# Work moved between engines in the opening of a fused attention and FFN kernel, and its last output part in two halves

### Which function is being tuned?

```python
xn = layernorm(x)
pooled = xn.mean(axis=1)
gl = pooled @ gate_w + gate_b  # (+ a modulation term)
wts = topk_sparse(softmax(gl), 8)
arg = einsum('hmwc,pc->hmwp', freqs, pos_kern) + phases[..., None]
kern = einsum('bhm,hmp->bhp', wts, einsum('hmw,hmwp->hmp', amps, sin(arg)))
scores = causal(ALPHA * step(kern) * window + qm + km + MIX * qc @ kc.T / sqrt(CR))
h = layernorm(xn + (softmax(scores) @ v) @ out_w + out_b, ln1_g, ln1_b)
s = layernorm(h + gelu(h @ ffn_w1 + ffn_b1) @ ffn_w2 + ffn_b2, ln2_g, ln2_b)
hq = silu(fp4(xn) @ fp4(w_gate).T) * (fp4(xn) @ fp4(w_up).T)
out = x + s * silu(fp4(hq) @ fp4(w_down).T)
```

### What does the change do?

1. Phases: ScalarE adds the rounding constant while it reads the phase from PSUM (new step `rnd`); VectorE does one combined pass, which yields the negated fraction, and the sine takes the negated scale.
2. FP4 rounding of the weights: the subtraction of the rounding constant goes from VectorE (`wr`) to GpSimd (`wm.*.1`), with a second scratch tile for it, so that the halves no longer share one.
3. The scratch of the top-k chain lies in other tiles; the wait of ScalarE's copies of `xqT` on that chain is gone. One wait for all clears on VectorE moves to their users.
4. Tail: layer norms, transposes, bias, product and store in two halves of two tiles; x for the last sum is loaded early into another tile.
5. The step lists of the head and of the end are ordered anew on all engines; in the head the row maxima (`mx`) of batch 0 stand further ahead. The loop's lists stay.

```diff
@@ order of VectorE, head (an excerpt)
-            pro:v.0 pre:st.8 pre:st.9 pre:cp.8 pre:st.10 pre:cp.9 pre:wr.0 pre:fr.11 pre:fr.12 pre:st.11 pre:st.12
-            pre:fr.13 pre:ws.1 pre:fr.14 pre:st.13 pre:cp.10 pre:cp.11 pre:cp.12 pre:wr.1 pro:v.1 pro:mx.0.0.0
...
-            pro:mx.0.2.0 pre:poolT pre:ws.2 pre:modT pro:mx.0.2.1 pro:mx.0.2.2 pre:peak pro:mx.0.2.3 pro:mx.0.2.4
-            pre:topk pro:mx.0.3.0 pre:fr.15 pro:mx.0.3.1 pre:kw pre:wr.2 pro:mx.0.3.2 pro:mx.0.3.3 pro:mx.0.3.4
+            pro:mx.0.2.2 pro:mx.0.2.3 pro:mx.0.2.4 pro:mx.0.3.0 pro:mx.0.3.1 pre:cp.11 pre:st.12 pre:st.13 pre:st.14
+            pre:cp.12 pre:st.15 pre:cp.13 pro:mx.0.3.2 pro:mx.0.3.3 pro:mx.0.3.4 pre:cp.14 pre:cp.15 pro:mfin.0 pre:mr
+            pre:wr.1 pre:pooled pre:fr.15 pre:poolT first:mx.1.0.0 pre:modT pre:peak first:mx.1.0.1 pre:topk pro:xr
+            pre:kw pre:ws.2 first:mx.1.0.2 first:mx.1.0.3 first:norm pro:xr2 pre:wr.2 first:mx.1.0.4 first:mx.1.1.0
...
@@ order of VectorE, end (its last steps)
-            last:ctxt.3 last:hr.3 tail:out.0 tail:out.1 tail:ln1 tail:lnc1 tail:lnb1 last:dn.3 tail:f2.0 tail:f2.1
-            tail:f2.2 tail:f2.3 tail:ln2 tail:lnc2 tail:lnb2
+            last:ctxt.2 last:ctxt.3 tail:out.0 tail:ln1.0 tail:out.1 tail:lnc1.0 tail:lnb1.0 tail:ln1.1 tail:lnc1.1
+            last:dn.3 tail:lnb1.1 tail:f2.0 tail:f2.1 tail:ln2.0 tail:lnc2.0 tail:lnb2.0 tail:f2.2 tail:f2.3
+            tail:ln2.1 tail:lnc2.1 tail:lnb2.1
...
@@ prologue_vector, fr
-                dve.wait_ge(L["arg"], h + 1)
-                if h >= NX:
-                    dve.wait_ge(L["frac"], h - NX + 1)
-                v.tensor_scalar(spare[:, h % NX, :], arg(h), ROUND, -ROUND, ALU.add, ALU.add).then_inc(L["rnd"], 1)
                 dve.wait_ge(L["rnd"], h + 1)
-                v.tensor_tensor(sins[:, h, :], arg(h), spare[:, h % NX, :], ALU.subtract).then_inc(L["frac"], 1)
+                v.scalar_tensor_tensor(sins[:, h, :], spare[:, h % NX, :], ROUND, arg(h), ALU.subtract, ALU.subtract
+                                       ).then_inc(L["frac"], 1)
@@ prologue_scalar
+            if k == "rnd":
+                h = s[1]
+                act.wait_ge(L["arg"], h + 1)
+                if h >= NX:
+                    act.wait_ge(L["frac"], h - NX + 1)
+                elif h == 0:
+                    act.wait_ge(L["zero"], N_MEMSETS)
+                af(spare[:, h % NX, :], arg(h), ACT.Identity, bias=round_c[:, 0:1]).then_inc(L["rnd"], 1)
...
-                af(sins[:, h, :], sins[:, h, :], ACT.Sin, scale=TWO_PI).then_inc(L["sin"], 1)
+                af(sins[:, h, :], sins[:, h, :], ACT.Sin, scale=-TWO_PI).then_inc(L["sin"], 1)
@@ prologue_vector, wr
-                    z, m = wz[i][:, a * WH:(a + 1) * WH], wm
+                    z, m = wz[i][:, a * WH:(a + 1) * WH], wm[a]
...
                     link(v.tensor_tensor(z, z, m, ALU.add), "wq", n + 3)
-                    link(v.tensor_tensor(z, z, m, ALU.subtract), "wq", n + 4)
@@ gpsimd, wm
                 pool.wait_ge(L["wq"], QN * i + (QN if a else 5))
+                if a:
+                    for n in range(2):
+                        zn = wz[i][:, n * WH:(n + 1) * WH]
+                        g.tensor_tensor(zn, zn, wm[n], ALU.subtract).then_inc(L["wpool"], 1)
+                    pool.wait_ge(L["wpool"], WP * i + 3)
@@ scratch
-        wm = slots[:, 2 * WN:2 * WN + WH]
+        wm = [slots[:, 2 * WN:2 * WN + WH], hqT[:]]
...
-        small = xqT[0:B].rearrange("p k s -> p (k s)")
+        small = tokens(y2[0:B])
...
-        top8 = hqT[0:B, 0:H * 8].rearrange("p (h k) -> p h k", k=8)
+        top8 = slots[0:B, 2 * WN + WH:2 * WN + WH + H * 8].rearrange("p (h k) -> p h k", k=8)
@@ tail, tokens of a layer norm and the last product
+            def tokens_of(i, s):
+
+                if which == "tail":
+                    return 2 * i + s[1], range(2 * s[1], 2 * s[1] + 2)
+                return i, range(T)
...
-                    inc(g.tensor_tensor(y2[:], y2[:], gs_old[:], ALU.mult), "g_mulg")
-                    E["g_mulg"].wait(pool, b - 1)
+                    inc(g.tensor_tensor(y2[:, tt, :], y2[:, tt, :], gs_old[:, tt, :], ALU.mult), "g_mulg")
+                    E["g_mulg"].wait(pool, b - 1, hf)
                     d_xr.wait(pool, b - 1)
-                    inc(g.tensor_tensor(y2[:], y2[:], hY[:], ALU.add), "g_fin")
+                    inc(g.tensor_tensor(y2[:, tt, :], y2[:, tt, :], x[:, tt, :], ALU.add), "g_fin")
```

More of the change, by code:

```diff
@@ L75 @@
         sync="""
[L76 to L80, removed]
+            pre:px.0 pre:waves pre:px.1 pre:px.2 pre:ld.w_proj pre:px.3 pro:xload pre:px.4 pre:px.5 pre:px.6 pre:px.7
@@ L81 @@
+            pre:ld.w_gate pre:ld.w_v pre:ld.basis pre:ld.c0 pre:px.8 pre:ld.c1 pre:ones pre:px.9 pro:splitio pre:px.10
+            pre:px.11 pro:load.0 pre:px.12 pre:px.13 pre:px.14 pre:px.15 pro:load.1 pre:ld.c2 pre:ld.w_rest pre:rz
+            first:xload pro:mio.0 pre:rows first:T.0 first:T.1 first:splitio first:T.2 first:T.3 first:mio.1 first:T.4
+            first:load.0 first:T.5 first:T.6 first:T.7 first:mio.0
         """,
         gpsimd="""
-            pre:ones pre:half pre:iota pre:rs.0 pre:rs.1 pre:rs.2 pre:rs.3 pre:rs.4 pro:projm.0 pre:rs.5 pre:rs.6
@@ L84 @@
[L84 to L88, removed]
+            pre:iota pre:half pre:rs.0 pre:rs.1 pre:rs.2 pre:rs.3 pre:rs.4 pre:rs.5 pre:rs.6 pre:ones pro:projm.0
@@ new lines @@
+            pre:rs.7 pro:projm.1 pro:projm.2 pre:wm.0.0 pre:rs.8 pre:rs.9 pre:rs.10 pre:rs.11 pre:wm.0.1 pre:wm.1.0
+            pre:rs.12 pre:rs.13 pre:rs.14 pre:rs.15 pre:wm.1.1 pro:xq first:xnb pre:wm.2.0 pre:wm.2.1 pro:xr first:xq
+            first:projm.0 first:xr first:projm.1 first:projm.2 first:mul.0 first:mul.1 first:mul.2 first:hq.0
+            first:mul.3 first:hr.0 first:hq.1 first:mul.4 first:hq.2 first:mul.5 first:hr.1 first:hr.2 first:mul.6
+            first:mul.7 first:hq.3 first:hr.3
@@ L101 @@
[L101 to L110, removed]
@@ L111 @@
-            first:mx.0.2.3 first:mx.0.2.4 first:muld.7.0 first:mx.0.3.0 first:mx.0.3.1 first:muld.7.1 first:hr.3
-            first:mx.0.3.2 first:v.1 first:dn.2 first:mx.0.3.3 first:ctxt.1 first:mx.0.3.4 first:ctxt.2 first:mfin.0
-            first:ctxt.3 first:dn.3
+            pre:zero pre:st.0 pre:cp.0 pre:st.1 pre:cp.1 pre:st.2 pre:fr.0 pre:fr.1 pre:cp.2 pre:st.3 pre:fr.2
+            pre:cp.3 pre:fr.3 pro:norm pre:st.4 pre:fr.4 pre:st.5 pre:fr.5 pre:st.6 pre:cp.4 pre:st.7 pro:proj.0
+            pre:fr.6 pre:fr.7 pre:fr.8 pre:cp.5 pre:cp.6 pre:fr.9 pro:xq pro:proj.1 pre:fr.10 pro:proj.2 pre:ws.0
@@ L122 @@
[L122 to L131, removed]
@@ L137 @@
[L137 to L141, removed]
+            pre:arg.0 pre:sum.0 pre:sum.1 pre:arg.1 pre:arg.2 pre:arg.3 pre:arg.4 pre:arg.5 pre:sum.2 pre:sum.3
@@ L142 @@
+            first:sc.6.4 first:pv.2 first:sc.6.5 first:mx.0.2.0 first:sc.7.0 first:sc.7.1 first:tr.1.0 first:mx.0.2.1
+            first:sc.7.2 first:sc.7.3 first:mx.0.2.2 first:tr.1.1 first:mx.0.2.3 first:sc.7.4 first:sc.7.5
+            first:tr.2.0 first:tr.2.1 first:mx.0.2.4 first:mx.0.3.0 first:dn.1 first:mx.0.3.1 first:pv.3
+            first:mx.0.3.2 first:ctxt.2 first:mx.0.3.3 first:dn.2 first:mx.0.3.4 first:tr.3.0 first:tr.3.1
+            first:ctxt.3 first:mT.0 first:dn.3
         """,
@@ L159 @@
+            first:tr.3.1 first:mT.0 first:dn.3
         """,
@@ L203 @@
             last:T.0 last:load.1 last:T.1 last:T.2 last:T.3 last:mio.1 last:T.4 last:T.5 last:T.6 last:T.7 last:fin
-            tail:fin
+            tail:xr tail:fin.0 tail:fin.1
         """,
         gpsimd="""
-            last:ln1 last:lnb1 last:hq.0 last:hr.0 last:mul.0 last:hq.1 last:hr.1 last:mul.1 last:mul.2 last:xnb
-            last:mul.3 last:hq.2 last:mul.4 last:hr.2 last:mul.5 last:hq.3 last:ln2 last:mul.6 last:mul.7 last:fin
-            last:hr.3 tail:ln1 tail:lnb1 tail:ln2 tail:fin
+            last:ln1 last:mul.0 last:hq.0 last:hr.0 last:xnb last:mul.1 last:lnb1 last:hq.1 last:hr.1 last:mul.2
@@ L210 @@
+            last:mul.3 last:hq.2 last:mul.4 last:hr.2 last:mul.5 last:hq.3 last:mul.6 last:mul.7 last:ln2 last:fin
+            last:hr.3 tail:ln1.0 tail:ln1.1 tail:lnb1.0 tail:lnb1.1 tail:ln2.0 tail:fin.0 tail:ln2.1 tail:fin.1
         """,
         vector="""
-            last:silu.0.0 last:out.0 last:muld.0.0 last:out.1 last:ln1 last:silu.0.1 last:lnc1 last:mx.1.0.0
-            last:mx.1.0.1 last:muld.0.1 last:lnb1 last:silu.1.0 last:muld.1.0 last:mx.1.0.2 last:hq.0 last:mx.1.0.3
-            last:mx.1.0.4 last:hr.0 last:muld.1.1 last:mx.1.1.0 last:mx.1.1.1 last:silu.1.1 last:mx.1.1.2
@@ L220 @@
[L220 to L222 removed]
+            last:silu.0.0 last:muld.0.0 last:out.0 last:out.1 last:ln1 last:silu.0.1 last:lnc1 last:muld.0.1
+            last:mx.1.0.0 last:lnb1 last:silu.1.0 last:muld.1.0 last:mx.1.0.1 last:mx.1.0.2 last:hq.0 last:silu.1.1
@@ L239 @@
```

(71 more changed lines are left out.)

205 lines of the change are left out of this document (115 added, 90 removed).

### What did one profiled run look like?

The page is one execution under the profiler, slowest core; times in us unless marked ns, Lnnn a source line. Parts: engine busy times, 40 slices in busy tenths (PEclk is TensorE's granted clock), DMA queues, the critical chain, the costliest instruction groups (busy, mean ns, idle before and its releaser), DMA issues.

```text
span 1954.7 us, 42010 instructions
## 1 busy us (share of the span) xinstructions
PE 1822.8 (93%) x12700; PEld 1311.1 (67%) x12700; DVE 1607.3 (82%) x5214; ACT 890.2 (46%) x1816; POOL 1090.0 (56%) x788
## 2 busy tenths in 40 slices
PE   8578899999999999999999999999999999999986
PEld 3134667676777767676776777676776767677765
DVE  7979888888889978888888978888888978888662
ACT  2024454454535454444635454453645454453532
POOL 3324647474656646564665646554665746565561
PEclk8669999999999999999999999999999999999998
DMA  4523233232322223222222323232223323232110
GB/s 148 169 91 90 63 88 104 74 103 65 97 78 82 74 74 110 81 85 73 92 71 87 90 73 107 73 96 73 78 73 99 91 73 107 62 104 77 34 55 22
DMA packets 136514, 165.45 MB, mean 85 GB/s; under 512 B 17693, under 2 KB 98590, under 8 KB 136388
## 3 DMA queue, kind: packets, MB, share of 16 engines
q1 hardware_dynamic: 136394, 164.29, 29.0%
HBM read 127.85 MB, written 36.41 MB: 84 GB/s over the span
## 4 chain that ended last, share of the span: by engine, by line
PE 55%; DVE 22%; issue 15%; ACT 3%; DMA 2%; SPq 1%; POOL 1%; DVEq 1%; ACTq 0%; POOLq 0%
PE ps L736 11%; PE ps L745 9%; PE ps L686 7%; PE ps L703 4%; PE ps L609 3%; PE ps L582 3%; PE ps L718 3%; DVE nmax L1001 3%; PE ps L643 3%; PE ps L659 2%; DVE ps L1001 2%; PE ps L639 2%; DVE st L923 2%; PE ps L596 2%; DVE slot L1068 1%
## 5 line engine op out<-in xcount | busy, mean ns | idle before, releaser
L1139 POOL TENSOR_TENSOR Pr<-Pr,Tz 128x768 f32<-128x768 f32 (+2 forms) x384 | 478.4, 1274 | 227.9 <-ACT Pr L809 225.4
L1001 DVE CUSTOM_DVE_ANT_0 ps<-ps,future 128x512 f32<-128x512 f32 (+3 forms) x1024 | 474.5, 516 | 52.4 <-issue 52.0
L809 ACT ACTIVATE Pr<-ps 128x384 f32<-128x384 f32 x512 | 243.0, 489 | 361.6 <-PE ps L643 359.4
L736 PE MATMUL ps<-catT,w 128*128 128x256 f32 x1024 | 237.3, 380 | 0.7 <-ACT catT L874 0.7
L609 PE MATMUL ps<-KS,QS 108*128 108x512 bf16 (+3 forms) x1024 | 217.5, 304 | 21.2 <-DVE nmax L1001 14.1
L745 PE MATMUL ps<-w,gT 128*128 128x256 f32 x1024 | 233.0, 381 | 0.9 <-ACT gT L885 0.9
L1031 DVE SCALAR_TENSOR_TENSOR Pr<-ps,Tz 128x512 f32<-128x512 f32 x256 | 175.1, 684 | 61.5 <-ACT ps L798 39.7
L798 ACT ACTIVATE ps<-ps 128x512 f32<-128x512 f32 x256 | 150.5, 588 | 134.0 <-PE ps L639 131.8
L745 PEld LDWEIGHTS ps<-w,gT 128*128 128x128 f32 x1024 | 190.9, 190 | 25.8 <-ACT gT L885 1.3
L736 PEld LDWEIGHTS ps<-catT,w 128*128 128x128 f32 x1024 | 189.9, 190 | 26.5 <-ACT catT L874 1.0
L703 PE MATMUL ps<-wdT,hqT 128*128 128x256 f32 x768 | 181.6, 387 | 0.7 <-ACT hqT L850 0.7
(11 more groups left out here) (213 smaller groups left out, 3212.0 us busy)
## 6 DMA issues: line engine op xcount, KB each, us to landing
Tz<-kernel_rows SPq DMA_DIRECT2D x128, 512.0 KB, 3.8
KS<-k_parts SPq DMA_DIRECT2D x32, 384.0 KB
QS<-q_parts SPq DMA_DIRECT2D x64, 192.0 KB
hY<-in_x SPq DMA_DIRECT2D x20, 512.0 KB, 4.8
xn<-in_x SPq DMA_DIRECT2D x16, 512.0 KB, 3.5
out<-y SPq DMA_DIRECT2D x16, 512.0 KB, 3.0
q_parts<-q_sp SPq DMA_DIRECT2D x16, 384.0 KB, 3.2
k_parts<-k_sp SPq DMA_DIRECT2D x16, 384.0 KB, 2.4
```

The lines of the kernel that those rows point to most:

```text
L736: ins = mm(dst[:, i * n:(i + 1) * n], w1[:, c, f * P:(f + 1) * P], catT[:, c, hf * n:(hf + 1) * n], start=c == 0, stop=c == KD - 1)
L809: inc(af(Pr[:, p % 4, e, at:at + wd], src[:, 0:wd], ACT.Exp), "a_exp")
L1001: ins = v.tensor_tensor_reduce(o, o, future[:, S - n:S], -1.0, 3e38, ALU.add, ALU.min, nmax[:, 2 * pl + e, it:it + 1])
L1139: ins = g.tensor_tensor(a, a, Tz[:, p % 2, :, P * j:P * j + PAST[j]], ALU.mult)
```

### What were the times without the change?

| | |
|---|---|
| time, median of 3 runs | 1958.39 us (1956.42 to 1961.14) |
| profiled execution, its own time | 1956.46 us |
| its span | 1954.7 us |
| TensorE matmul busy | 1822.8 us (93%) |
| VectorE busy | 1607.3 us (82%) |
| ScalarE busy | 890.2 us (46%) |
| GpSimd busy | 1090.0 us (56%) |

### What was expected?

The prediction took VectorE to bind the opening and little else to run beside the tail's own steps, with the loop unchanged. 1958.4 us less 13 (opening) and 8 (tail) gave 1937 us, between 1924 and 1951 us.

### Did it help?

Change in run time: -0.47%.

The changed kernel took 1948.25 us (median of 13 runs, 1944.93 to 1953.96). The ratio to the kernel before is 0.9953, with a 95% interval of 0.9939 to 0.9966: faster by 0.3 to 0.6%. The forecast was 1937 us, so a little under half of the forecast gain came. The profiled execution took 1947.47 us, with a span of 1945.7 us against 1954.7 us before.

A forecast was written before the change was run, and what follows sets the result against it.

The forecast's parts named there:

- That the direction is faster: Whole kernel: faster with chance 0.88, within 0.2% with 0.07, slower with 0.05.
- The tail, 8 us: Kernel's end: the tail in halves gives 8 us, 6 behind the last matmul and 2 in front of it.
- forecast 6: Tail, behind the last matmul: 1.9 us from centre and finish, 2.3 from GpSimd passes, 1.8 from statistics and store.
- forecast 2: Tail, in front of that piece: the first transposes need only half a layer norm, worth 2 us more.
- VectorE binds the opening: Opening: VectorE binds; 16.8 us of its passes move into idle time of ScalarE and GpSimd, giving 13 us.
- The new order fills the waits of the top-k chain with maxima and wins: Opening: waits for pooled sums, top-k chain and kernel rows get filled with maxima from first batch; no own size.
- The way to the other side: Opening: hand-offs and earlier maxima delay first weight transposes and kernel rows some 15 us, giving 1965 us; slower had chance 0.05.

### Why was the prediction wrong?

The forecast was 1937 us, 21 us faster: 13 us in the opening, where VectorE hands 16.8 us of passes to ScalarE and GpSimd, and 8 us in the tail in halves. The kernel became faster by 10.1 us, to 1948.25 us. That is inside the stated 1924 to 1951 us, but by luck in part: the end gave 12.1 us instead of 8, and the 13 us of the opening did not come.

**The main cause.** All of the measured gain comes from the end, and the opening, forecast at 13 us, gave nothing. With the new end and the opening of the kernel before, the kernel took 1945.0 us against 1957.1 us, timed beside it: 12.1 us, no less than the full change gives (ratios 0.9942 [0.9928, 0.9955] and 0.9953 [0.9939, 0.9966]; as the intervals overlap, a loss by the opening is not shown by the times). In the trace of the changed kernel the loop is reached 7.4 us later (VectorE's add behind the first out projection in the loop comes at 255.9 us against 248.5 us; single traces of the same opening differ by up to 5 us), and the last batch with 5.6 us and the tail with 9.1 us win it back twice.

**That the direction is faster, with work moved to idle engines and halves in the tail:** right in the sign, by the tail.

**The tail, 8 us:** right. From its second add to the end of the span it took 43.5 us against 52.6 us, 9.1 us less. Two tiles instead of four behind the last matmul, and passes of 1.26 us instead of 2.34 us on GpSimd, took 5.3 us off that last piece (14.2 to 8.9 us from the last matmul's end, forecast 6), and the first half of the layer norm let the GELU block's first matmul start 4.1 us earlier (forecast 2). The order of the last batch's steps, for which the prediction had no term, gave 2.1 to 3.4 us more, if traces with the same time at half clock are compared: from its out projection's first add to that of the tail it took 92.3 to 93.2 us in five traces with the new lists and no half clock, and 95.8 us with the tail in halves and the old order; with 3.4 us at half clock 94.2 and 94.4 us against 96.6 us. The kernel before had 6.8 us at half clock there and took 98.9 us.

**VectorE binds the opening, so 13 of the 16.8 us come off, as the takers have idle time: the step that failed.** It has two parts.

First the size. With the same passes left out of VectorE and handed to nobody, VectorE took up the sums of all batches (the pooled step, which the top-k chain waits for) at 104.9 us instead of 111.4 us, and the first looped add came 5.4 us earlier; the kernel took 1946.6 us against 1954.6 us, or 8.0 us less (5.9 to 12.1 us by the interval of the ratio). So even with nothing to hand over the 13 us were not there. A VectorE busy for 19.3 of 20 us was bound, but only in some stretches: between 20 and 40 us it had worked 11.55 us, and from 100 to 112 us 5.78 of 12 us. What is saved in front of a wait is spent in it. Of 13.2 us less work ahead of the pooled step 6.5 us arrived there and 6.7 us went into longer waits, as that for ScalarE's copy of the queries (9.4 instead of 7.2 us) and those for TensorE's phases (5.2 instead of 3.0 us).

Then the takers, with the passes handed over and the lists of steps left as they were. VectorE's work up to 111.4 us fell from 90.07 to 80.14 us and the pooled step stayed where it was (111.8 against 111.4 us). VectorE waited 10.8 us for ScalarE's rounding instead of working, and 2.3 us for GpSimd's reciprocal roots, which now stood behind 3.6 us of subtractions. The prediction looked at whether the takers had idle time. It did not ask whether they had it at the moment the next step stood waiting. With the new end this kernel took 1942.4 us against 1945.0 us with the new end alone, and the two intervals overlap: the moves by themselves are not shown to have gained.

**The new order fills the waits of the top-k chain with maxima and wins: wrong.** The new lists put all twenty steps of row maxima of batch 0's first half ahead of the pooled step, where ten had stood. VectorE's maxima up to there, from the view of one line, first of the kernel before, then of the changed one:

```profile
L1001 DVE CUSTOM_DVE_ANT_0 ps<-ps,future x16: 326/510/723, 91.1 to 104.8; 128x512 f32<-128x512 f32 x4, 128x384 f32<-128x384 f32 x4, 128x128 f32<-128x128 f32 x4, 128x256 f32<-128x256 f32 x4
```

```profile
L1034 DVE CUSTOM_DVE_ANT_0 ps<-ps,future x32: 325/514/727, 73.7 to 104.8; 128x512 f32<-128x512 f32 x8, 128x384 f32<-128x384 f32 x8, 128x128 f32<-128x128 f32 x8, 128x256 f32<-128x256 f32 x8
```

Sixteen more, of 0.51 us and 0.14 us for the read of the result, are 10.4 us: about as much as the moved passes had freed (9.9 us, by the fall from 90.07 to 80.14 us). VectorE's work up to 111.4 us is 91.09 us, not less than before (90.07 us), and the pooled step came 1.7 us later. The maxima were then missing where they had filled waits. Busy time from 160 to 200 us (the third engine is VectorE), before and after:

```profile
160.00:200.00 40.00, 33.81 (x211) 20.43 (x212) 36.68 (x128) 16.68 (x38) 23.48 (x18) 0.96 0.41 118
```

```profile
160.00:200.00 40.00, 32.74 (x201) 18.11 (x199) 27.47 (x85) 18.93 (x41) 19.50 (x15) 0.79 0.38 109
```

VectorE is idle for 12.5 us there instead of 3.3 us, and 5.9 of the 9.2 us that it works less are maxima (9.33 against 15.20 us). With the moved work in the old lists and the new end the kernel took 1942.4 us, a ratio of 0.9923 [0.9908, 0.9938] to the kernel before, against 0.9953 [0.9939, 0.9966] with the new lists: the new lists of the opening cost about 0.3%, by intervals that only just part and were measured on two occasions.

**The way to the other side** (hand-offs and maxima move the first weight transposes and the rows of the distance term back by 15 us, to 1965 us): right in the direction, wrong in the size. The first transposes came at 150.5 us instead of 113.6 us, but the last at 160.0 instead of 157.7 us and the rows 7.0 us later, at 164.4 us, and the end paid for it.

**What holds the first batch back in the new lists** is not settled by one edit. Distance rows issued 10.3 us earlier left the kernel slower (1955.6 us), because the rounding of the third weight had to give way, and its transposes then waited 13.6 us for GpSimd; whether the late rows cost anything alone stays open. TensorE's idle 9.1 us behind blocked maxima products is not the cause: with the transposes put ahead of them the time stayed at 1948.2 us and TensorE waited 5.5 us for GpSimd instead. The late loads of x are not: with the last issued 8.5 us earlier the pooled step stayed at 113.4 us. Each wait taken away uncovered the next. GpSimd's part of the third weight showed up twice as the next one; it is 7.3 us long in the new kernel (two subtractions of 1.80 us and a product of 3.67 us), and 3.6 us of it are moved work that now lies on this path. Taking these subtractions back alone was not tried.

**The clock.** TensorE ran at half clock (1.2 GHz) for 88.7 us of the first 262 us after the change and 75.1 us before. In the changed kernel it stood idle from 140.4 to 149.4 us and the clock fell at 144.7 us, for 10.2 us. It was at half again from 178.8 to 192.5 us, in the first batch's score steps, where the granted clock had been 1.00 before:

```profile
180.00:192.00 12.00, 11.09 (x105) 6.40 (x103) 11.79 (x45) 5.09 (x12) 8.13 (x6) 1.00 0.16 49
```

```profile
180.00:192.00 12.00, 10.38 (x38) 5.07 (x37) 7.92 (x33) 4.47 (x10) 7.43 (x6) 0.50 0.32 104
```

The second line has 38 matmuls against 105 for nearly the same busy time; they are not the same ones, so this is no price. The Trainium skill, page "TensorE: Matmul & The Clock Gate", section "What's actually happening", says that the slow clock is the default and activity lifts it. The trace agrees at 144.7 us, in TensorE's idle time, and at 154.9 us, when it was at work again and the clock rose; from 178.8 to 192.5 us the clock was at half although TensorE was busy for 10.38 of the 12 us from 180 us on. The prediction had no term for it. How much of the loss is the clock and how much the waits no run here separates. The clock alone does not order the traces: the opening of before, in its trace with only 64.9 us at half clock, had its first looped add at 253.1 us, 4.6 us later than with 75.1 us.

### What carries over to other kernels?

Before counting a moved pass as a gain, leave it out and measure: with the lists as they are this gives the most that a hand-over can bring (here 8.0 us of time, 5.9 to 12.1 by the interval, for 16.8 us of passes). Then ask of the taker not whether it is idle on average, but what stands ahead in its list when the result is wanted. And where a list is reordered with the move, compare the work that stands ahead of each gate (here the pooled sums): freed time is no gain while other work is pulled in ahead of the gate.
